# Attention on eight cores: score and chunk products issued as four 32-column tiles

### What is the reference?

```
Q, K, V = heads(x @ Wq.T + bq), heads(x @ Wk.T + bk), heads(x @ Wv.T + bv)   # x: layernorm of the input
scores = Q @ K.T / sqrt(16) + prior_lambda * gaussian_mask(2048)               # (4, 16, 2048, 2048)
out = softmax(scores) @ V
x = x_in + out @ Wo.T + bo
```

### Which lines change?

`scores` and `chunk` issue four matmuls where they issued one. Each takes 32 of the 128 weight columns, the same moving columns, and writes 32 of the 128 PSUM partitions. The semaphore is raised by the last of the four.

```diff
+STRIPS = range(4)
@@ scores
-            eng.matmul(bk, qp[s][0:96, qb * 128:qb * 128 + 128], kp[s][0:96, c * 512:c * 512 + 512], start=True, stop=True).then_inc(full, 1)
+            for j in STRIPS:
+                o = qb * 128 + 32 * j
+                m = eng.matmul(bk[32 * j:32 * j + 32, :], qp[s][0:96, o:o + 32], kp[s][0:96, c * 512:c * 512 + 512], start=True, stop=True, skip_group_check=True)
+            m.then_inc(full, 1)
@@ chunk
-                m = eng.matmul(w[:, o:o + w_], kp[s][0:99, kb * 128:kb * 128 + 128], qp[s][0:99, q:q + w_],
-                               start=bk not in begun, stop=True, skip_group_check=True)
+                for j in STRIPS:
+                    k0 = kb * 128 + 32 * j
+                    m = eng.matmul(w[32 * j:32 * j + 32, o:o + w_], kp[s][0:99, k0:k0 + 32], qp[s][0:99, q:q + w_],
+                                   start=bk not in begun, stop=True, skip_group_check=True)
```

### What did one profiled run look like?

How to read it: one execution, slowest core, us unless ns; L and a number is a source line. 1 busy time by engine, 2 the same in 40 slices (tenths; PEclk the granted TensorE clock), 3 DMA queues, 4 the chain that set the end, 5 groups by cost and what they waited for, 6 DMA issues and landing times. The chain is left out here.

```text
span 1001.7 us, 19804 instructions; the slowest of 8 cores (982.2 to 1001.7 us)
## 1 busy us (share of the span) xinstructions
PE 913.9 (91%) x7302; PEld 564.3 (56%) x7302; DVE 762.0 (76%) x1836; ACT 592.8 (59%) x1059; POOL 307.1 (31%) x376
## 2 busy tenths in 40 slices
PE   3899999999999999999998688998889889997887
PEld 2544333334344343343433576887778778886786
DVE  5777777788888788888840578998786588997864
ACT  2443555566666566666676345887753448887631
POOL 2551110100110111010000246888320158885240
PEclk9876888899999899999999899999999999999999
DMA  7522011111112421111100135645320236545000
GB/s 196 136 91 46 5 29 32 30 42 46 46 41 52 109 54 49 46 47 52 24 8 8 38 101 138 154 107 121 110 71 8 66 92 146 146 100 145 9 16 32
DMA packets 57327, 69.82 MB, mean 70 GB/s; under 512 B 13747, under 2 KB 39054, under 8 KB 57230
## 3 DMA queue, kind: packets, MB, share of 16 engines
q1 hardware_dynamic: 57230, 68.55, 26.8%
HBM read 31.15 MB, written 8.67 MB: 40 GB/s over the span
## 5 line engine op out<-in xcount | busy, mean ns | idle before, releaser
L701 ACT ACTIVATE a_pr<-a_w 128x1024 f32<-128x1024 f32 (+9 forms) x289 | 264.3, 960 | 145.9 <-PE a_w L565 143.2
L799 DVE TENSOR_REDUCE a_mx<-a_b 128x1 f32<-128x512 f32 x338 | 218.0, 684 | 35.9 <-PE a_b L537 35.3
L537 PE MATMUL a_b<-a_kp,a_qp 96*128 96x512 bf16 x551 | 196.2, 403 | 8.4 <-DVE a_mx L799 4.2
L554 PE MATMUL a_w<-a_qp,a_kp 99*128 99x512 bf16 (+36 forms) x832 | 182.7, 327 | 7.2 <-ACT a_pr L701 3.9
L584 PE MATMUL a_po<-a_pr,a_v 128*32 128x289 f32 x2048 | 160.6, 424 | 0.1
L806 DVE CUSTOM_DVE_ANT_0 a_junk<-a_b,a_gw 128x512 bf16<-128x512 f32 x184 | 126.1, 685 | 20.2 <-PE a_b L537 13.7
L554 PEld LDWEIGHTS a_w<-a_qp,a_kp 99*128 99x128 bf16 x832 | 73.9, 101 | 105.7 <-ACT a_pr L701 33.8
L537 PEld LDWEIGHTS a_b<-a_kp,a_qp 96*128 96x128 bf16 x551 | 45.5, 99 | 106.5 <-issue 66.3
L1361 PE MATMUL l_G<-l_weights,l_hT 128*128 128x512 f32 x342 | 89.0, 405 | 2.6 <-DVE l_hT L1557 2.4
L1736 POOL TENSOR_TENSOR l_p<-l_p,l_rc 128x512 f32<-128x512 f32 (+1 forms) x72 | 85.2, 1209 | 12.6 <-DVE l_rc L1629 12.6
L1499 ACT ACTIVATE l_p<-l_p,l_nm 128x256 f32<-128x256 f32 (+1 forms) x144 | 71.4, 498 | 27.2 <-DVE l_nm L1620 26.9
(11 more groups left out here) (241 smaller groups left out, 1553.2 us busy)
## 6 DMA issues: line engine op xcount, KB each, us to landing
l_keys<-l_queries SPq DMA_DIRECT2D x114, 128.0 KB
l_queries<-l_queries SPq DMA_DIRECT2D x76, 128.0 KB, 2.4
k_parts<-raw SPq DMA_DIRECT2D x8, 384.0 KB, 2.7
a_kp<-k_parts SPq DMA_DIRECT2D x16, 192.0 KB, 3.3
raw<-in_wqkv SPq DMA_DIRECT2D x6, 512.0 KB, 5.4
raw<-in_w SPq DMA_DIRECT2D x2, 1408.0 KB, 8.0
a_rt<-in_rotary SPq DMA_DIRECT2D x19, 128.0 KB, 2.6
scaled_tables<-a_rt SPq DMA_DIRECT2D x19, 128.0 KB, 2.0
```

Of the source, the lines that this page charges most:

```text
L537: eng.matmul(bk, qp[s][0:96, qb * 128:qb * 128 + 128], kp[s][0:96, c * 512:c * 512 + 512], start=True, stop=True).then_inc(full, 1)
L554: m = eng.matmul(w[:, o:o + w_], kp[s][0:99, kb * 128:kb * 128 + 128], qp[s][0:99, q:q + w_], start=bk not in begun, stop=True, skip_group ...
L701: t = eng.activation(pr[:, o:o + w], wide[n % 2][:, 0:w], ACT.Exp, scale=0.25)
L799: t = eng.tensor_reduce(mx[g % 2][:, qb, c:c + 1], banks[i], X, ALU.max)
```

### How long did it take before?

| | |
|---|---|
| median of 3 runs | 1003.19 us (1000.65 to 1004.5) |
| the profiled execution | 1003.45 us |
| its span, slowest core | 1001.7 us (cores 982.2 to 1001.7) |
| PE busy | 913.9 us (91%), 7302 matmuls |
| weight loads (PEld) busy | 564.3 us |
| VectorE busy | 762.0 us (76%) |
| ScalarE busy | 592.8 us (59%) |
| matmuls of `scores`, L537 | 196.2 us busy, 551 records |
| matmuls of `chunk`, L554 | 182.7 us busy, 832 records |
| matmuls of `values_product`, L584 | 160.6 us busy, 2048 records |

### What did the forecast say?

The prediction took TensorE to bound the first attention until VectorE takes over. From 1003 us it subtracted 29 for changes of tiling and added 8 for waits and narrow pieces, giving 982 us, range 966 to 1010.

### What happened to the run time?

The kernel now needs 1.2% less time.

The changed kernel takes 992.86 us, median of 11 runs (988.37 to 1052.86), beside 1004.09 us of the kernel before on the same chips. The ratio is 0.9881, with a 95% interval of 0.9845 to 0.9917: about 12 us faster.

The account below looks back on a forecast made before the run.

Parts of the forecast that it names:

- What bounded the stage: First attention: TensorE bounds it, busy 99.35 of 100 us, VectorE 86.13, ScalarE 65.59; saved TensorE time shortens the kernel.
- Strips stream side by side: Extra scores: four strips of 512 columns take 0.33 us until the next full-width matmul, where one after another takes 0.88.
- The changes of tiling: First attention: going over to strips costs 0.09 us, back 0.11; removing both saves 0.20 in about 145 pairs, 29 us.
- the term for waits: First attention: 8 us taken off for scores finding no free bank, with three between VectorE and TensorE, and narrow chunk pieces.
- The rival: Scores and chunks: issue too slow, 0.26 us per group of four, 1408 groups lose 56 us, about 1030 us; slower: 0.22.
- 28 a microsecond: Bands and value products: 32 matmuls started in 1.15 us, so issue should keep up with the 23 a microsecond needed.
- The sum: Whole kernel: 1003 us less 29 saved plus 8 lost makes 982 us.

### Why the direction was right and the gain came out at little more than half

Below, the stage is the time from the first to the last value product of the first attention, a head is one of its 16 parts, and an engine that is lightened works on half of its columns and leaves out the other half.

**What bounded the stage.** The prediction read from the busy shares (99 of 100 us on TensorE) that TensorE bounds the first attention. That holds, but not as fully as the shares say: with full-width matmuls kept and both ScalarE and VectorE given half their columns, the stage fell from 437.2 to 415.2 us. Of these 22.0 us, some 7 lie in the last two heads, where scores run only at the start and ScalarE is the busiest engine after TensorE; 15 lie in the first 14. The kernel before already had waits in TensorE's stream that its busy time, with modelled and overlapping ends, did not show.

**Strips stream side by side.** It took four strips of 512 columns to need no more than one full-width matmul. The trace of the changed kernel confirms it, 0.22 us for four and 0.44 for the twelve of a chunk. The Trainium skill (TensorE: Matmul & The Clock Gate, Part 3) puts a pack of tiles at the time of one matmul and about 4 ns for each further tile. The trace agrees: four strips of a score take 0.39 to 0.42 us from the start of the first to the end of the last, one full-width matmul 0.38 to 0.39.

**The changes of tiling, the main cause of the gain.** The prediction priced the two changes between full width and strips at 0.20 us a pair of steps (four scores and two chunks), 29 us in all. Scores in strips and chunks at full width, with four changes a pair instead of two, made the stage 22.4 us longer than before, while all in strips made it 11.5 us shorter. That a mix costs time and a uniform tiling saves it shows that the change of tiling is the cause. Its size was a little too high: with half of ScalarE's and VectorE's columns left out in both, a head ran in 24.9 to 25.1 us against 26.6, which is 0.18 us a pair or 26 us over 16 heads. The whole stage gained 21.7 us, since two heads fell short. In the fifteenth, 2.0 us longer with strips, chunks waited for the row of maxima and the granted clock was 0.93 in three of four cores (waits for the row over the stage: 9.6 us in 8 waits of the weight loads on one core, 2.9 in 4 with full width); why the ninth gained only 0.4 us stays open. The Trainium skill (TensorEngine Tiling (Array Packing), Key Properties) says that changing the tiling mode drains TensorE, while changing the tile does not. The trace agrees in that a change cost 0.09 to 0.14 us beyond the stream and a step between strips nothing.

**The step that failed is the term for waits.** It took off 8 us for scores that find no free bank and for narrow pieces of chunks, VectorE's banks being the one brake it named. What was given back is some 10 us of 21.7 in the stage, or 0.7 to 1.0 us of the 1.6 to 1.7 that a head could have gained. And it is not VectorE alone. Giving ScalarE half its columns raised what the strips save from 11.5 to 16.7 us, giving VectorE half as well raised it to 21.7. In the changed kernel, lightening ScalarE shortened the stage by 16.0 us and lightening VectorE by 8.7, but 7.8 of the 16.0 lie in the last two heads, where the strips save 1.9 us in all. In the first 14 heads ScalarE is worth 8.2 us, VectorE 8.8 and both together 27.4: they hold TensorE up to about the same degree, and neither can be relieved alone. ScalarE was busy for only 66% of the time before and stood in no term of the sum. But a chunk needs one of two wide buffers, and ScalarE takes 1.02 us for each of a pair's two exponentials. In 212 of the 289 chunks the exponential waits for the bands at the pair's end, and the second chunk of the next pair waits for the second exponential. Such a loop can bind at two thirds busy; that it is this loop is read from the program, while the runs show only that ScalarE's time matters. A third, smaller part is the row of maxima, which chunks wait for. The lists of what ended the idle time before the chunks' weight loads (core 0; us, times; the exponentials are L701 and L703 before, L709 and L711 after) show both grow. Before:

```profile
  ACT a_pr L701: 41.1, 102
  ACT a_pr L703: 11.5, 27
...
  DMA a_qp<-a_row: 0.8, 2
```

After:

```profile
  ACT a_pr L709: 53.6, 153
  ACT a_pr L711: 13.7, 31
  DMA a_qp<-a_row: 4.3, 5
```

In the changed kernel one of these waits for the row stopped this core's matmuls for 1.0 us and another for 0.67.

The clock tells the same from another side. In four cores the granted clock was 0.81, between TensorE's levels of 1.2 and 2.4 GHz, from about 100 to 200 us, in both kernels. There TensorE was slower and the other engines were not, so less was waited for: the third head fell from 31.9 to 30.3 us in these cores, 1.6 us, and from 27.95 to 27.1, 0.85 us, in the four at full clock. These are core 3's windows, before and then after:

```profile
100.00:180.00 80.00, 80.00 (x680) 31.35 (x673) 59.80 (x136) 45.27 (x57) 10.58 (x33) 0.81 0.09 21
```

```profile
100.00:180.00 80.00, 79.74 (x1420) 47.57 (x1416) 63.32 (x144) 48.63 (x62) 10.44 (x32) 0.81 0.09 22
```

TensorE is busy for all of the 80 us before and nearly all after, and VectorE has 17 us and ScalarE 31 us to spare, so almost the full price of the changes, 1.6 us a head at full clock, comes back as time.

**The rival** had four times the matmuls and weight loads come too slowly, which would have made it 1030 us. It did not happen: a chunk's twelve matmuls with their twelve loads take 0.44 us, 27 a microsecond, chunk after chunk, and no gap stands between them. The prediction expected this from 28 a microsecond over a stretch of 1.15 us, and there it misread the rows: half of the 32 records are products of 32-bit values, which leave two records for each matmul, so 24 matmuls had started, 21 a microsecond. That is less than the 23 the change needed on average, so that this step came out was in part luck.

**The sum.** 29 saved less 8 lost was to make the kernel 21 us faster; some 22 less 10 made it 12 us faster, 992.9 us. The time lies in the range of 966 to 1010. What stays open: VectorE was not lightened alone with full width, so the split between the two engines is known for the strips only. How the waits for the row of maxima would change the time by themselves was not tried.

### What carries over to other kernels?

Where a stream mixes matmuls of full width with column strips, count the changes between them: each cost a tenth of a microsecond at full clock here, and issuing the full-width ones (96 or 99 rows, bfloat16, up to 512 columns) as four strips as well cost nothing in the stream. Before taking that saving as time, look at the loops through buffers and not only at busy shares: here an engine that was busy for two thirds held TensorE up. Relieve one engine alone and the other takes its place; look also at the stage's last stretch by itself, where other engines may be busy than before it. Half a strip conversion was worse than none.

### What did the runs show of the hardware that was not expected?

Column strips of 512 bfloat16 columns and 96 rows stream at full rate four at a time (0.22 us), although a group now has four weight loads. Idle time of the weight loads with no wait that the profile shows ("issue") was 59.2 us before the scores' loads and 38.1 us before the bands' on core 0. It fell to 9.8 and 2.2 us with strips throughout, and with strips in the scores alone the scores' loads had 70.6 us of it: it comes and goes with the changes of tiling. And lightening two engines together gave 32.2 us where each alone gave 16.0 and 8.7.
